# The last stage of a routed feed-forward layer folded into the block before it

**Profile.** How to read it: one execution, slowest core, us unless ns; L and a number is a source line. 1 busy time by engine, 2 the same in 40 slices (tenths; PEclk the granted TensorE clock), 3 DMA queues, 4 the chain that set the end, 5 groups by cost and what they waited for, 6 DMA issues and landing times. The chain is left out here.

```text
span 1261.5 us, 28429 instructions
## 1 busy us (share of the span) xinstructions
PE 1196.3 (95%) x8838; PEld 912.5 (72%) x8838; DVE 905.5 (72%) x1995; ACT 791.4 (63%) x2264; POOL 814.1 (65%) x888
## 2 busy tenths in 40 slices
PE   7799999979999999999999999999999879999992
PEld 6588888856667666666667667766666668888881
DVE  6775344468888888888888997798998767533543
ACT  4665665656667666667667667767666656555552
POOL 4233356259888788788787787677666437666662
PEclk8899999989999999999999999999999969999996
DMA  9135122122221222122212222211221051113223
GB/s 323 32 96 155 57 56 70 42 69 56 62 53 42 60 60 50 44 60 54 57 46 51 62 64 51 60 43 43 52 49 37 18 184 43 47 50 113 62 63 110
DMA packets 87758, 86.54 MB, mean 69 GB/s; under 512 B 11248, under 2 KB 78704, under 8 KB 87232
## 3 DMA queue, kind: packets, MB, share of 16 engines
q1 hardware_dynamic: 76640, 65.50, 20.1%
q0 software_dynamic: 8864, 18.17, 5.2%
q10 hardware_dynamic: 2112, 1.05, 0.3%
HBM read 33.43 MB, written 17.69 MB: 41 GB/s over the span
## 5 line engine op out<-in xcount | busy, mean ns | idle before, releaser
L1915 POOL TENSOR_SCALAR at_prob<-at_prob,at_rec 128x128 f32<-128x128 f32 (+3 forms) x256 | 311.8, 1223 | 154.2 <-DVE at_rec L2126 152.3
L2306 ACT ACTIVATE at_prob<-at_s,at_nb 128x128 f32<-128x128 f32 (+3 forms) x512 | 264.7, 535 | 16.8 <-DVE at_nb L2118 13.4
L2317 ACT ACTIVATE at_probT<-at_pt 128x128 f32<-128x128 f32 (+3 forms) x256 | 105.2, 437 | 223.5 <-PE at_pt L2022 223.1
L790 POOL DMA_INDIRECT f_xb<-xn_dram,f_source x142 | 141.2, 994 | 160.4 <-PE f_b L1285 100.3
L2118 DVE TENSOR_REDUCE at_nb<-at_s 128x2 f32<-128x256 f32 (+3 forms) x256 | 203.5, 816 | 7.8 <-PE at_s L2008 7.8
L1447 DVE TENSOR_TENSOR f_hid<-f_b,f_silu 128x512 f32<-128x512 f32 x142 | 98.5, 693 | 135.8 <-PE f_b L1298 99.6
L2022 PE MATMUL at_pt<-ident,at_prob 128*128 128x128 f32 x1280 | 183.1, 275 | 5.5 <-DVE at_probT L2140 1.6
L2112 DVE TENSOR_TENSOR at_turned<-at_pj,rope 128x1024 f32<-128x1024 f32 x122 | 148.9, 1220 | 44.7 <-PE at_pj L1969 41.7
L2003 PE MATMUL at_s<-at_KT,at_QT 64*128 64x128 f32 (+3 forms) x1024 | 175.2, 460 | 5.2 <-DMA at_KT<-at_probT 2.8
L1909 POOL TENSOR_TENSOR at_R<-at_turned 128x512 f32<-128x512 f32 x126 | 157.4, 1268 | 24.0 <-DVE at_turned L2112 24.0
L2022 PEld LDWEIGHTS at_pt<-ident,at_prob 128*128 128x128 f32 x1280 | 140.9, 141 | 26.9 <-issue 15.5
(11 more groups left out here) (326 smaller groups left out, 2220.1 us busy)
## 6 DMA issues: line engine op xcount, KB each, us to landing
at_QT<-at_R SPq DMA_DIRECT2D x128, 128.0 KB, 2.4
at_KT<-at_R SPq DMA_DIRECT2D x124, 128.0 KB, 2.4
ys_dram<-y SPq DMA_DIRECT2D x71, 64.0 KB, 1.7
f_down<-down_t SPq DMA_DIRECT2D x2, 2048.0 KB, 9.3
xn_dram<-f_xn SPq DMA_DIRECT2D x12, 256.0 KB, 6.7
f_xb<-xn_dram,f_source POOLq DMA_INDIRECT x142, 2.5
X<-x SPq DMA_DIRECT2D x4, 512.0 KB, 6.2
gate<-gate_t SPq DMA_DIRECT2D x8, 256.0 KB, 5.1
```

The costliest lines, as they stand in the source:

```text
L790: pool.indirect_dma_start(out=xb[j % AHEAD][:, :], out_offset=None, in_=xn_dram, in_offset=bass.IndirectOffsetOnAxis(ap=routing.source[:, ...
L1915: pool.tensor_scalar(w, w, rec[:, q, 1:2], None, ALU.mult).then_inc(probB_ready, 1)
L2306: act.activation(prob[q][:, h, :], s_bank[q % 2][:, h, 0:n], ACT.Exp, bias=nb[:, q, h:h + 1], scale=1.0, accum_out=sums[:, q, h:h + 1]).th ...
L2317: act.activation(probT[0][:, 0:q + 1, q * P:(q + 1) * P], pt_bank[0][:, at:at + (q + 1) * P].rearrange("p (b r) -> p b r", r=P), ACT.Copy) ...
```

**Timings so far.**

| what | before |
|---|---|
| time, median of 3 runs | 1267.34 us |
| the profiled execution's own time | 1263.21 us |
| its span | 1261.5 us |
| PE busy | 1196.3 us (95%) |
| DVE busy | 905.5 us (72%) |
| ACT busy | 791.4 us (63%) |
| POOL busy | 814.1 us (65%) |
| PE busy from 1239.70 to 1261.50 us of the span | 0.00 us |

**Task.**

```python
def ffn(x):                                  # x: 4096 x 128, 8 experts of width 512, top 2
    logits = x @ router_w.T
    top_vals, top_idx = top_k(logits, 2)
    weights = softmax(top_vals)
    out = 0
    for e in range(8):
        y = silu(x @ gate_w[e].T) * (x @ up_w[e].T) @ down_w[e].T
        out = out + combine[:, e:e + 1] * y  # combine: weights at top_idx, else 0
    return out

x = x + 0.5 * ffn(layernorm(x))
x = x + attention(layernorm(x))
x = x + 0.5 * ffn(layernorm(x))
```

**Modification.** The separate stage is gone. SyncE, behind its work for groups 0 to 3, waits itself for the scatters and issues the eight loads in the order of groups 6, 4, 5, 7, into the buffers of groups 0 to 3. The rows of `ys_dram` are ordered by partition (row p * 32 + n for partition p of tile n), so the four rows that one partition reads of a group are neighbours, 2 KB in one piece instead of four pieces of 512 bytes; the scatter's targets are worked out for that. GpSimd and ScalarE have group 6 and the second half of group 7, VectorE has groups 4 and 5 and the first half of 7. SyncE's queue stores groups 4 and 5, ScalarE's 6 and 7. The router's weights stay in SBUF from the first feed-forward instead of being loaded again at the start of the attention.

```diff
     def targets(self, dve, r):
...
         link(dve.tensor_tensor(spot, spot, self.const.dump[:, some], ALU.mult))
-        link(dve.tensor_tensor(spot, spot, found[:, 1, some], ALU.add))
-        link(dve.scalar_tensor_tensor(out=spot, in0=found[:, 0, some], scalar=float(P), in1=spot,
+        link(dve.scalar_tensor_tensor(out=spot, in0=found[:, 1, some], scalar=float(NB), in1=spot,
                                       op0=ALU.mult, op1=ALU.add))
-        dve.tensor_scalar(self.target[:, some], spot, -1.0, None, ALU.add).then_inc(self.lists_ready, 1)
+        link(dve.scalar_tensor_tensor(out=spot, in0=self.blank[:, some], scalar=float(NB * P - NB), in1=spot,
+                                      op0=ALU.mult, op1=ALU.add))
+        link(dve.tensor_tensor(spot, spot, found[:, 0, some], ALU.add))
+        dve.tensor_scalar(self.target[:, some], spot, -float(NB), None, ALU.add).then_inc(self.lists_ready, 1)
...
+            BY_POOL, BY_DVE, SHARED = LEAD_GROUPS + 2, (LEAD_GROUPS, LEAD_GROUPS + 1), LEAD_GROUPS + 3
...
                 def _(sp):
                     scattered(sp)
+                    def load(g, into):
+                        for k in range(2):
+                            rows = ys_dram[k * NB * P:(k + 1) * NB * P, :].rearrange("(p n) d -> p n d", n=NB)
+                            sp.dma_start(into[:, k, :, :], rows[:, 4 * g:4 * g + 4, :]
+                                         ).then_inc(got_in[g % LEAD_GROUPS], 16)
...
+                    for k in range(AHEAD):
+                        sp.wait_ge(y_out[k], 16 * ((BLOCKS - k + AHEAD - 1) // AHEAD))
+                    for g in (BY_POOL, *BY_DVE, SHARED):
+                        load(g, lead_got[g % LEAD_GROUPS])
+                    for m, g in enumerate(BY_DVE):
+                        sp.wait_ge(dve_added, 8 * m + 8)
+                        store(g)
+                    sp.wait_ge(stored, 16 * GROUPS)
...
                 if out is not None:
-                    for k in range(AHEAD):
-                        pool.wait_ge(y_out[k], 16 * ((BLOCKS - k + AHEAD - 1) // AHEAD))
+
+                    for m, (g, tiles) in enumerate(((BY_POOL, slice(0, 4)), (SHARED, slice(2, 4)))):
+                        some = X[:, 4 * g + tiles.start:4 * g + tiles.stop, :]
+                        for k in range(2):
+                            pool.wait_ge(weighted, 2 * m + k + 1)
+                            if k:
+                                pool.wait_ge(pool_added, 2 * m + 1)
+                            pool.tensor_tensor(some, lead_got[g % LEAD_GROUPS][:, k, tiles, :], some, ALU.add
+                                               ).then_inc(pool_added, 1)
...
                     routing.odds(act, 1, exp_ready)
+                    act.wait_ge(shares_ready, 1)
+                    for g, tiles in ((BY_POOL, range(0, 4)), (SHARED, range(2, 4))):
+                        act.wait_ge(got_in[g % LEAD_GROUPS], 64)
+                        for k in range(2):
+                            for t in tiles:
+                                n, some = 4 * g + t, lead_got[g % LEAD_GROUPS][:, k, t, :]
+                                one = act.activation(some, some, ACT.Copy, scale=wts[:, 2 + k, n:n + 1])
+                            one.then_inc(weighted, 1)
...
+                    added = 0
+                    for g, tiles in ((BY_DVE[0], range(0, 4)), (BY_DVE[1], range(0, 4)), (SHARED, range(0, 2))):
+                        dve.wait_ge(got_in[g % LEAD_GROUPS], 64)
...
         work.close()
-
-        if out is None:
-            return
-        LATE = range(LEAD_GROUPS, GROUPS)
...
-        with nc.Block() as block:
...
             def _(sp):
-                sp.dma_start(lead.router[:, :], lead.router_t).then_inc(lead.w_in, 16)
                 for n in range(ROTATIONS):
```

More of the change, by code:

```diff
@@ L70, in macaron @@
         wts = sb("wts", [P, 4, NB])
+        router = sb("router", [P, E])
         W = w_qk.shape[1] + w_v.shape[1]
@@ L119, in _ @@
                                    base=0, pattern=[[-1, P]], channel_multiplier=1).then_inc(consts, 1)
-        ffn(nc, "f1", X, xn_dram, ys_dram, gate, up_hi, up_lo_dram, gate_t, up_t, down_t, router_t, ident,
+        ffn(nc, "f1", X, xn_dram, ys_dram, gate, up_hi, up_lo_dram, gate_t, up_t, down_t, (router_t, router), ident,
             stats, mean, rstd, tmpa, tmpb, wts, NB, E, FC, (loaded, consts), None,
@@ L125, in macaron @@
         with ExitStack() as second:
-            lead = Lead(nc, second, X, xn_dram, router_t, ident, stats, mean, rstd, tmpa, tmpb, wts, const, NB, E)
+            lead = Lead(nc, second, X, xn_dram, router, ident, stats, mean, rstd, tmpa, tmpb, wts, const, NB, E)
             attention(nc, X, w_hi, w_lo, wo, rope, wts, ys_dram, ident, identb, causal,
@@ L129, in macaron @@
                       home, odd_got, odd_in, lead)
-            ffn(nc, "f2", X, xn_dram, ys_dram, gate, up_hi, up_lo_dram, None, None, down_t, router_t, ident,
+            ffn(nc, "f2", X, xn_dram, ys_dram, gate, up_hi, up_lo_dram, None, None, down_t, (None, router), ident,
                 stats, mean, rstd, tmpa, tmpb, wts, NB, E, FC, None, out, None, const, y, None, odd_got, lead)
@@ L236, in made @@
         pool.wait_ge(ready, count + 16)
-        pool.tensor_scalar(self.dump[:, :], self.first_place[:, :], self.tokenp[:, 0:1], float(2 * self.NB * P),
+        pool.tensor_scalar(self.dump[:, :], self.first_place[:, :], self.tokenp[:, 0:1],
+                           float(2 * self.NB * P + self.NB),
                            ALU.add, ALU.add).then_inc(ready, 1)
@@ L387, in odds, with shares @@
         act.activation(self.wts[:, 1, tiles], self.wts[:, 0, tiles], ACT.Exp).then_inc(ready, 1)
-    def shares(self, dve, r, ready):
+    def shares(self, dve, r, ready, done=None):
         wts, link = self.wts, self.link
@@ L396, in shares @@
         link(dve.tensor_scalar(wts[:, 2, tiles], wts[:, 2, tiles], 0.5, None, ALU.mult))
-        link(dve.tensor_tensor(wts[:, 3, tiles], wts[:, 2, tiles], wts[:, 1, tiles], ALU.mult))
+        last = dve.tensor_tensor(wts[:, 3, tiles], wts[:, 2, tiles], wts[:, 1, tiles], ALU.mult)
+        if done is None:
+            link(last)
+        else:
+            last.then_inc(done, 1)
+            dve.wait_ge(done, 1)
     def totals(self, dve, r, totals):
@@ L585, in targets @@
         some, link = slice(self.listed[r].start, self.listed[r].stop), self.link
-        spot, found = self.spot[:, some], self.found
+        spot, found, NB = self.spot[:, some], self.found, self.NB
         link(dve.tensor_scalar(spot, found[:, 1, some], 0.0, None, ALU.is_equal))
         link(dve.tensor_tensor(spot, spot, self.const.dump[:, some], ALU.mult))
-        link(dve.tensor_tensor(spot, spot, found[:, 1, some], ALU.add))
-        link(dve.scalar_tensor_tensor(out=spot, in0=found[:, 0, some], scalar=float(P), in1=spot,
+        link(dve.scalar_tensor_tensor(out=spot, in0=found[:, 1, some], scalar=float(NB), in1=spot,
                                       op0=ALU.mult, op1=ALU.add))
-        dve.tensor_scalar(self.target[:, some], spot, -1.0, None, ALU.add).then_inc(self.lists_ready, 1)
+        link(dve.scalar_tensor_tensor(out=spot, in0=self.blank[:, some], scalar=float(NB * P - NB), in1=spot,
+                                      op0=ALU.mult, op1=ALU.add))
+        link(dve.tensor_tensor(spot, spot, found[:, 0, some], ALU.add))
+        dve.tensor_scalar(self.target[:, some], spot, -float(NB), None, ALU.add).then_inc(self.lists_ready, 1)
     def owned(self, r):
@@ L640, with __init__ @@
 class Lead:
-    def __init__(self, nc, ctx, X, xn_dram, router_t, ident, stats, mean, rstd, tmpa, tmpb, wts, const, NB, E):
+    def __init__(self, nc, ctx, X, xn_dram, router, ident, stats, mean, rstd, tmpa, tmpb, wts, const, NB, E):
         def sem(n):
             return ctx.enter_context(nc.semaphore("f2_" + n))
-        self.X, self.xn_dram, self.router_t, self.ident, self.E, self.LEAD = X, xn_dram, router_t, ident, E, const.lead
+        self.X, self.xn_dram, self.ident, self.E, self.LEAD = X, xn_dram, ident, E, const.lead
         self.NB = NB
@@ L652, in __init__ @@
         self.routing = Routing("f2", nc, ctx, ctx, const, wts, NB, E, const.lead, None)
-        self.router = ctx.enter_context(nc.sbuf_tensor("f2_router", [P, E], F32))
+        self.router = router
         self.shift = ctx.enter_context(nc.sbuf_tensor("f2_shift", [P, NB], F32))
         self.xts = self.routing.space
-        self.w_in = sem("w_in")
         self.xn_ready = sem("xn_ready")
@@ L722, in judge @@
         pe.wait_ge(self.xts_ready, g + 1)
-        pe.wait_ge(self.w_in, 16)
         for t in range(4):
@@ L740, in ffn @@
     SPLITS = gate_t is not None
+    router_t, router = router_t
     loaded, consts = loaded or (None, None)
@@ L761, in ffn @@
         bank = [ps(f"b{k}") for k in range(8)]
-        w_in = lead.w_in if lead else sem("w_in")
+        if SPLITS:
+            w_in = sem("w_in")
         down_in = sem("down_in")
```

(50 more changed lines are left out.)

**Predicted.** TensorE bounds most of the program, but a serial chain runs behind the last scatter. Savings 3.1 + 0.7 + 1.7 = 5.5 us, off a 1267.34 us median that may lie a little high, gave 1261.4 us, range 1257.5 to 1264.8.

**Outcome.** The kernel needs nearly the same time, 0.36% less.

The changed kernel took 1262.11 us (median of 14 runs, 1257.35 to 1264.24); the kernel before, run beside it, 1265.93 us (median of 14 runs, 1263.02 to 1268.25). The ratio is 0.9964, with a 95% interval of 0.9952 to 0.9976, that is 3.0 to 6.1 us less. The profiled execution has a span of 1258.3 us against 1261.5.

A forecast was written before the change was run, and what follows sets the result against it.

The forecast's parts named there:

- the block boundary: Between last scatter and first load: SyncE waiting itself starts loads 2.6 to 3.5 us sooner, likeliest 3.1.
- a scatter lands 2.2 us from its issue: At the last scatter: the median landing delay, putting the last rows in place between 1240.9 and 1241.8 us.
- The longer pieces of the loads: In the last eight loads: 2 KB pieces take 9.3 to 9.7 us, not 10.2; saves 0.5 to 0.9, likeliest 0.7.
- The sharing of the last group: Sums behind the last landing: VectorE keeps four of group 7's eight; saves 1.4 to 2.0 us, likeliest 1.7.
- the starting point: Whole kernel before: median 1267.34 us, from which the gain was taken, said to lie perhaps a little high.
- The rival that the prediction feared: At the scatters: strided targets land later, about 0.15 us for each of 71 blocks, giving 1272; slower had chance 0.03.

**Why the predicted time was right, and where the steps to it missed.**

The prediction was 1261.4 us, from a gain of 5.5 us in three terms; 1262.11 were measured. The medians differ by 3.8 us and the tail, the time from the start of the last scatter to the end, became 3.64 us shorter: 22.82 us before, 19.18 after.

**The main cause: the block boundary.** Expected saving 3.1 us, measured 3.45. Before, all engines had to leave one block of the program before the next began, and the first load was issued 5.81 us behind the start of the last scatter; with SyncE waiting for the scatters itself it is 2.36 us, and the scatter's landing takes 2.24 of these. With this part alone done, the tail was 19.36 us, against 19.18 for the whole change, and the kernel took 1261.81 us. With the separate block alone put back into the changed kernel it took 1265.98 us, the time of before (ratio 1.0004), and the tail was 22.25 us. So the boundary is the gain. What the other parts add is 0.2 us of tail without the block and 0.6 us with it, in one execution of each kernel, and nothing that the medians show. What the engines do in the 3.4 us is not seen in the trace. The prediction's estimate that a scatter lands 2.2 us from its issue was met. The Trainium skill, "DMA: Bandwidth & Descriptors", section "Anatomy of one DMA — SWDGE (gpsimd) path", gives a DMA issued by GpSimd a fixed cost of about 2.0 us; the 2.24 us measured here are near it.

**The longer pieces of the loads: real, but worth nothing.** Expected 0.7 us; from first load to last landing the time fell from 10.2 to 8.9 us, so more than expected. It does not reach the end: with the old order of the rows put back into the changed kernel, the last landing came 1.15 us later and the tail stayed the same, 19.20 us against 19.18. The step that failed was to take the last landing for the point from which the end is counted, as it was before. In the changed kernel VectorE had begun 6 of its 20 additions when group 7 had landed. With the new order alone in the kernel before, where the last landing does set the end, nothing was gained either (ratio 0.9998, 0.9987 to 1.0008): there the last load landed as late as before. Why it did is not settled.

**The sharing of the last group: 1.7 us expected, 0.1 found.** In the changed kernel the additions behind the last landing take 5.13 us instead of 4.03, but 1.1 us of that is only the other side of the earlier landing. With the old order of the rows, where the last load lands 10.0 to 10.1 us behind the first, they took 4.07 us with the last group shared, its loads in the new order, and 4.21 us with VectorE adding all of it. The prediction halved VectorE's 4.03 us for group 7, and missed two things that can be read in the kernel before. First, VectorE's groups are now loaded second and third, so that it starts 6.4 us behind the first load and not 3.7, and comes to group 7 late. Second, and this turned out to be what counts: eight additions took 2.31 us there as long as GpSimd was idle, and the 4.03 us were no slow additions that could be halved, but two held by GpSimd's, for 0.7 and 1.0 us. The rows of the kernel before, for a group without GpSimd and for the second of the two held ones:

```profile
1248.20 2.31 DVE L1597 SCALAR_TENSOR_TENSOR X<-f_got,wts,X 128x128 f32<-128x128 f32 x8 [8.21 <-DMA f_got<-ys_dram]
...
1255.77 1.38 POOL L1585 TENSOR_TENSOR X<-f_got,X 128x512 f32<-128x512 f32 x1
1255.96 1.34 DVE L1597 SCALAR_TENSOR_TENSOR X<-f_got,wts,X 128x128 f32<-128x128 f32 x1
```

Each addition of GpSimd that falls beside VectorE's holds one of these until it ends: of the four additions of GpSimd in the changed kernel, one of 1.26 us held VectorE for 1.0 us and two of 0.86 us for about 0.47 us each; the first was over before VectorE began. Handing half of group 7 to GpSimd takes four additions of 0.27 us, 1.1 us, off VectorE and puts about 0.95 us of holding on it. With GpSimd's additions left out, VectorE's 20 took 5.71 us instead of 7.65 and the tail 16.84 us. Loading VectorE's first group first was no cure: it started 2.4 us earlier, waited 1.5 us for its next group, was held by all four of GpSimd's additions instead of three, and ended where it had (tail 19.26 us).

The Trainium skill, "SBUF — State Buffer", section "Who interferes with whom", states the rule by which this comes out: a VectorE instruction with two inputs in SBUF and a GpSimd instruction that reads SBUF contend for a read interface that they share, and the order of issue decides which of the two is blocked. The trace agrees: in the changed kernel an addition of VectorE, which reads the loaded rows and `X`, both in SBUF, started 0.06 us behind GpSimd's and ended 0.15 us after it, 1.35 us in all; another, which started 0.06 us ahead of GpSimd's, took 0.35 us, as it does alone.

**What the forecast got by luck.** The gain was forecast 1.7 us too large, and the starting point was too high: the 1267.34 us for the kernel before were 1265.93 over more runs, 1.4 us less, of which the prediction had allowed for 0.4. The two errors partly cancel, so that 1261.4 lies 0.7 us from the measured time. The interval of the gain, 3.0 to 6.1 us, includes 5.5; the traces do not. Of the terms, 3.1 was nearly right, and the 2.4 us for the other two came to 0.2 us: the tail was 19.36 us with the boundary alone gone and 19.18 us with everything. The rival that the prediction feared, scatters that land later for their strided targets, did not appear: the last ones landed 2.2 us from their issue at the median before and after.

**What to carry to other kernels.**

A boundary between blocks of a program that lies on the chain is a wait for the slowest engine plus a price, 3.4 us in each of the three kernels here that have one; put the wait for the one event that matters on the queue that issues the next transfer. Before work is moved from VectorE to GpSimd, look whether both add from SBUF at the same time: if each GpSimd instruction holds one of VectorE's until it ends, sharing gains only what runs while VectorE would be idle anyway. A faster transfer is worth something only if its landing, and not a queue of work behind an earlier landing, sets the end.

**What the runs showed of the hardware that was not expected.**

The times of one kernel spread over 7 us (1257.35 to 1264.24 for the changed one), far more than the parts in question, and the spread goes with the granted TensorE clock: the runs of the changed kernel with a mean clock of 0.978 took 1257.4 to 1260.0 us, those with 0.972 took 1262.5 to 1264.2. The difference arises in earlier stages. Busy time by windows (us of PE, PEld, DVE, ACT, POOL with their counts, granted clock, DMA share, GB/s), of the changed kernel:

```profile
200.00:300.00 100.00, 92.39 (x613) 74.11 (x613) 58.03 (x126) 58.72 (x161) 53.23 (x53) 0.97 0.25 60
```

and of the one with VectorE's group loaded first:

```profile
200.00:300.00 100.00, 92.70 (x584) 74.24 (x583) 52.94 (x124) 55.82 (x153) 51.12 (x48) 0.91 0.23 57
```

In the same stretch, which the order of the last loads does not touch, TensorE was busy for 92 us in both, but 613 matmuls are recorded in one and 584 in the other, with a granted clock of 0.97 against 0.91 of full speed: more of the stretch ran at 1.2 instead of 2.4 GHz. In steps of 10 us from 260 to 290 us the clock was 1.00, 0.66 and 1.00 in the changed kernel and 0.89, 0.50 and 0.76 in the other. In both, TensorE had been busy all the time from 200 to 250 us, and then for 8.6 of the 10 us up to 260 and 7.2 of the 10 us up to 270. The last scatter started at 1241.84 instead of 1239.12 us; a second stretch, from 1000 to 1060 us, had 0.80 against 0.83. What makes one execution get the lower clock for longer was not tried. It is why a difference of 1 us in the tail can be read from the traces and hardly from the medians of ten runs.
